# First attention: the order of TensorE's and VectorE's work from a walk through the phase; the sums' transfers on SyncE's queue

**Profile.** How to read it: one execution, slowest core, us unless ns; L and a number is a source line. 1 busy time by engine, 2 the same in 40 slices (tenths; PEclk the granted TensorE clock), 3 DMA queues, 4 the chain that set the end, 5 groups by cost and what they waited for, 6 DMA issues and landing times. The chain is left out here.

```text
span 2887.5 us, 75227 instructions
## 1 busy us (share of the span) xinstructions
PE 2288.2 (79%) x29867; PEld 1516.4 (53%) x29867; DVE 1612.8 (56%) x3766; ACT 1272.9 (44%) x2743; POOL 645.0 (22%) x1060
## 2 busy tenths in 40 slices
PE   4673888888885269999995667999999999983384
PEld 3341344434434269999994332566566665643353
DVE  4595777777753401111113657888777878824743
ACT  0242555555562023333331343666666766760032
POOL 7552233333331711111110000000000000001543
PEclk6786899999996579999997787999999999995587
DMA  4247444444401332342223375242332422205455
GB/s 122 73 146 154 65 69 69 69 69 67 67 21 23 115 108 96 96 154 94 96 93 118 98 219 88 36 73 44 54 59 45 68 47 44 48 15 131 111 165 190
DMA packets 217189, 254.02 MB, mean 88 GB/s; under 512 B 39037, under 2 KB 167373, under 8 KB 216710
## 3 DMA queue, kind: packets, MB, share of 16 engines
q1 hardware_dynamic: 173190, 168.80, 28.3%
q0 software_dynamic: 19776, 44.22, 5.1%
q10 hardware_dynamic: 23872, 36.19, 4.0%
HBM read 276.06 MB, written 87.74 MB: 126 GB/s over the span
## 5 line engine op out<-in xcount | busy, mean ns | idle before, releaser
L1094 ACT ACTIVATE attn_prob<-attn_ps_scores_and_out 128x512 f32<-128x512 f32 (+3 forms) x1792 | 873.7, 556 | 586.7 <-PE attn_ps_scores_and_out L1008 337.4
L788 DVE CUSTOM_DVE_ANT_0 attn_junk<-attn_ps_aux,all_bias_strip 128x1024 bf16<-128x1024 f32 x512 | 610.0, 1222 | 133.2 <-PE attn_ps_aux L769 129.6
L769 PE MATMUL attn_ps_aux<-attn_k_rows,attn_q_rows 96*32 96x512 bf16 (+3 forms) x7168 | 546.1, 374 | 119.6 <-DMA attn_k_rows<-qk_parts 73.4
L1008 PE MATMUL attn_ps_scores_and_out<-attn_q_rows,attn_k_rows 122*32 122x512 bf16 (+4 forms) x7168 | 585.9, 363 | 30.9 <-ACT attn_prob L1094 14.4
L788 DVE CUSTOM_DVE_ANT_0 attn_junk<-attn_ps_aux,attn_mask 128x896 bf16<-128x896 f32 (+7 forms) x512 | 361.4, 752 | 92.6 <-PE attn_ps_aux L769 90.3
L769 PEld LDWEIGHTS attn_ps_aux<-attn_k_rows,attn_q_rows 96*32 96x32 bf16 x7168 | 206.7, 99 | 334.6 <-DVE attn_mx L788 135.5
L1008 PEld LDWEIGHTS attn_ps_scores_and_out<-attn_q_rows,attn_k_rows 122*32 122x32 bf16 (+1 forms) x7168 | 221.5, 97 | 224.6 <-ACT attn_prob L1094 82.1
L1629 ACT ACTIVATE experts_hidden<-experts_ps_hidden,kept_b 128x128 f32<-128x128 f32 x568 | 162.7, 368 | 347.1 <-PE experts_ps_hidden L1582 347.1
L1045 PE MATMUL attn_ps_scores_and_out<-attn_prob,attn_v 128*32 128x256 f32 x4096 | 278.6, 382 | 8.7 <-issue 7.9
L1582 PEld LDWEIGHTS experts_ps_hidden<-experts_xT_tile,experts_w 128*128 128x128 f32 x2272 | 267.5, 194 | 8.1 <-DMA experts_w<-L_ffn_W 4.5
L1582 PE MATMUL experts_ps_hidden<-experts_xT_tile,experts_w 128*128 128x128 f32 x2272 | 267.9, 277 | 4.1 <-DMA experts_w<-L_ffn_W 4.1
(11 more groups left out here) (236 smaller groups left out, 2403.9 us busy)
## 6 DMA issues: line engine op xcount, KB each, us to landing
experts_w<-L_ffn_W ACTq DMA_DIRECT2D x142, 1024.0 KB
qk_parts<-proj_part SPq DMA_DIRECT2D x192, 128.0 KB, 2.4
attn_q_rows<-qk_parts SPq DMA_DIRECT2D x192, 128.0 KB, 4.4
attn_k_rows<-qk_parts SPq DMA_DIRECT2D x192, 128.0 KB, 7.2
v_rows<-proj_v_stage SPq DMA_DIRECT2D x16, 1024.0 KB, 5.2
attn_v<-v_rows SPq DMA_DIRECT2D x32, 512.0 KB, 9.4
combine_y_rows<-y_rows SPq DMA_DIRECT2D x24, 512.0 KB, 8.6
experts_x_tile<-x_rows SPq DMA_DIRECT2D x71, 128.5 KB, 2.1
```

Of the source, the lines that this page charges most:

```text
L769: mm = pe.matmul(cols[c:c + CG, h, k0:k1], qst[g % G][0:PROD, j + h, q:q + CG], kst[g % G][0:PROD, j + h, k0:k1], start=True, stop=True)
L788: ins = dve.tensor_tensor_reduce(junk[:, n % 4, h * w:(h + 1) * w], cols[:, h, 0:w], added, 1.0, NEG, ALU.add, ALU.max, mx[:, g % 2, c + h ...
L1008: mm = pe.matmul(bank[c:c + CG], kst[g % G][0:KS, j, kt * P + c:kt * P + c + CG], qst[g % G][0:KS, j, q0:q1], start=True, stop=True)
L1094: act.activation(prob[:, n % PROB_SLOTS, at:512], psS[:, n % S_SLOTS, at:512], ACT.Exp).then_inc(probs_ready, 1)
```

**Starting point.**

| what | value |
|---|---|
| median of 3 runs | 2882.76 us |
| profiled execution, its own time / span | 2889.28 / 2887.5 us |
| busy, whole span: PE, DVE, ACT, POOL | 79%, 56%, 44%, 22% |
| masks of the first attention, first and last start | 301.8 and 875.6 us |
| stretch 320 to 340 us: PE, DVE, ACT busy of 20 us | 17.43, 15.40, 13.09 |
| stretch 380 to 400 us: PE, DVE, ACT busy of 20 us | 16.70, 15.18, 8.38 |

**Reference program.**

```python
q = _apply_rope(q, cos, sin)
k = _apply_rope(k, cos, sin)
scores = jnp.einsum('bhqd,bhkd->bhqk', q, k) * scale
scores = jnp.where(causal[None, None], scores, -jnp.inf)
attn = jax.nn.softmax(scores, axis=-1)
out = jnp.einsum('bhqk,bhkd->bhqd', attn, v)
out = out.transpose(0, 2, 1, 3).reshape(Bv, Sv, D_MODEL)
return jnp.einsum('bsd,ed->bse', out, Wo)
```

**Patch.** A new class, `Lanes`, steps through the causal phase while building the program. It keeps one clock for each of TensorE, ScalarE, VectorE and GpSimd, with fixed durations for pieces and hops, and picks at each step which TensorE piece comes next; invert and norm are put in VectorE's order once the assumed delay of their transfers has passed. A piece that could start earliest (rounded to 10 ns) is taken; ties go by how far ScalarE's and VectorE's clocks are ahead of TensorE's. The second attention keeps the old rule. In the first attention the fold, store and spread transfers move from GpSimd's queue to SyncE's, behind the loads of q, k and v and ahead of the store of the next maxima. No instruction's shape or count changes.

```diff
+class Lanes:
+    HOP, BACK, FOLD, SPREAD, STORE = 220, 60, 4000, 7000, 2500
+    FEED_ACT, FEED_DVE = 600, 1200
+    def __init__(self, groups, places, units, s_slots, prob_slots, jobs, width, crossed):
+        self.NG, self.places, self.units, self.jobs = groups, places, units, jobs
+        self.s_slots, self.prob_slots, self.width, self.crossed = s_slots, prob_slots, width, crossed
+        self.NS = len(places) // groups
+        self.order = []
+        self.pe = self.act = self.dve = self.pool = 0
+        self.full, self.done, self.cleared, self.summed = [], [], {}, []
+        self.next_move, self.moved = None, {}
+        self.freed, self.negated, self.turned = [], {}, {}
+        self.maxima = self.turns = self.inverts = self.norms = 0
+        self.inverted, self.normed, self.outs, self.last = {}, {}, [], None
+    def pe_time(self, x):
+        kind = x[0]
+        if kind == "score":
+            return max(110, 0.43 * self.width(*x[2:4]))
+        if kind == "pv":
+            return max(250, 1.68 * self.width(*x[2:4]))
+        if kind == "max":
+            qt, j, heads = self.jobs[x[2]]
+            return heads * sum(max(110, 0.43 * min(512, P * (qt + 1) - k)) for k in range(0, P * (qt + 1), 512))
+        return 130 if kind == "turn" else 1750
+    def dve_time(self, x):
+        if x[0] == "max":
+            qt, j, heads = self.jobs[x[2]]
+            return heads * (78 + 1.042 * P * (qt + 1))
+        return 200 if x[0] == "turn" else 620
+    def run_act(self):
+        while True:
+            if self.next_move is not None:
+                p = self.next_move
+                if len(self.summed) <= p:
+                    return
+                self.act = max(self.act, self.summed[p] + self.HOP) + 550
+                self.moved[self.places[p][0:2]] = self.act
+                self.next_move = None
+            n = len(self.done)
+            s, u = divmod(n, self.units)
+            if s == len(self.places):
+                if self.places[-1][0:2] in self.moved:
+                    return
+                self.next_move = s - 1
+                continue
+            if n >= len(self.full):
+                return
+            g, r, kt = self.places[s]
+            if u == 0 and n >= self.prob_slots:
+                p = s - self.prob_slots // self.units
+                if len(self.summed) <= p:
+                    return
+                self.act = max(self.act, self.summed[p] + self.BACK)
+            self.act = max(self.act, self.full[n] + self.HOP) + 60 + 0.83 * self.width(r, kt)
+            self.done.append(self.act)
+            if self.crossed(r, kt):
+                self.pool = max(self.pool, self.act + self.BACK) + 270
+                self.cleared[s] = self.pool
+            if u == self.units - 1 and kt == 0 and s:
+                self.next_move = s - 1
+    def run_sums(self, now):
+        while True:
+            g, n = self.inverts, self.norms
+            if g < self.NG and g <= n and (g, 1) in self.moved and self.moved[g, 1] + self.FOLD <= max(self.dve, now):
+                self.dve = max(self.dve, self.moved[g, 1] + self.FOLD) + 400
+                self.inverted[g] = self.dve
+                self.order.append(("invert", g, 0))
+                self.inverts += 1
+            elif (n < g and self.inverted[n] + self.SPREAD <= max(self.dve, now)
+                  and not (n % 2 == 0 and self.outs)):
+                self.dve = max(self.dve, self.inverted[n] + self.SPREAD) + 1150
+                self.normed[n] = self.dve
+                self.order.append(("norm", n, 0))
+                self.norms += 1
+                if n % 2 == 1:
+                    self.outs = [("out", n // 2, i) for i in range(4)]
+            else:
+                return
+    def choices(self):
+        found, n, p, NJ = [], len(self.full), len(self.summed), len(self.jobs)
+        last = len(self.places) * self.units
+        if n < last:
+            s, u = divmod(n, self.units)
+            g, r, kt = self.places[s]
+            t = self.pe
+            ready = n < self.s_slots or len(self.done) > n - self.s_slots
+            if n >= self.s_slots and ready:
+                t = max(t, self.done[n - self.s_slots] + self.BACK)
+            if s % self.NS == 0 and u == 0:
+                ready = ready and g in self.turned
+                t = max(t, self.turned.get(g, 0) + self.STORE)
+            if ready:
+                found.append((t, ("score", g, r, kt, u)))
+        if p < len(self.places) and len(self.done) >= (p + 1) * self.units:
+            g, r, kt = self.places[p]
+            t = max(self.pe, self.done[(p + 1) * self.units - 1] + self.BACK, self.cleared.get(p, 0) + self.BACK)
+            before = self.places[p - 1][0:2] if kt == 0 and p else None
+            if before in self.moved:
+                t = max(t, self.moved[before] + self.BACK)
+            if before is None or before in self.moved:
+                found.append((t, ("pv", g, r, kt)))
+        begun = self.places[min(n, last - 1) // self.units][0] - (n % (self.NS * self.units) == 0)
+        slot = max(self.pe, self.freed[-2] + self.BACK) if len(self.freed) >= 2 else self.pe
+        g, i = divmod(self.maxima, NJ)
+        more = g < self.NG and g <= begun + 2
+        turn = (max(slot, self.negated[self.turns] + self.BACK), ("turn", self.turns, 0)
+                ) if self.turns in self.negated and self.turns <= begun + 1 else None
+        out = (max(slot, self.normed[2 * self.outs[0][1] + 1] + self.BACK), self.outs[0]) if self.outs else None
+        if turn and turn[0] <= slot:
+            found.append(turn)
+        elif out and (not more or self.last != "out" and out[0] <= self.pe + 100):
+            found.append(out)
+        elif more:
+            found.append((slot, ("max", g, i)))
+        elif turn:
+            found.append(turn)
+        return found
+    def rank(self, choice):
+        t, x = choice
+        if x[0] == "score":
+            need = 0 if self.act - self.pe < self.FEED_ACT else 2
+        elif x[0] == "pv":
+            need = 1
+        else:
+            need = -1 if self.dve - self.pe < self.FEED_DVE else 3
+        return round((t - self.pe) / 10), need, t
+    def take(self, choice):
+        t, x = choice
+        self.order.append(x)
+        self.pe = t + self.pe_time(x)
+        if x[0] == "score":
+            self.full.append(self.pe)
+        elif x[0] == "pv":
+            self.summed.append(self.pe)
+        else:
+            self.last = x[0]
+            self.dve = max(self.dve, self.pe + self.HOP) + self.dve_time(x)
+            self.freed.append(self.dve)
+            if x[0] == "turn":
+                self.turned[x[1]] = self.dve
+                self.turns += 1
+            elif x[0] == "out":
+                self.dve += 1300 * (x[1] % 2)
+                self.outs.remove(x)
+            else:
+                self.maxima += 1
+                if x[2] == len(self.jobs) - 1:
+                    self.dve += 330
+                    self.negated[x[1]] = self.dve
+    def plan(self):
+        total = self.NG * len(self.jobs)
+        while (len(self.summed) < len(self.places) or self.maxima < total or self.turns < self.NG
+               or self.norms < self.NG or self.outs):
+            self.run_act()
+            self.run_sums(self.pe)
+            found = self.choices()
+            if found:
+                self.take(min(found, key=self.rank))
+            elif self.inverts <= self.norms:
+                self.run_sums(self.moved[self.inverts, 1] + self.FOLD)
+            else:
+                self.run_sums(self.inverted[self.norms] + self.SPREAD)
+        return self.order
...
+        if causal:
+            order = Lanes(NG, places, UNITS, S_SLOTS, PROB_SLOTS, jobs,
+                          lambda r, kt: 512 * (r + 1) - max(kt * P, 512 * r), crossed).plan()
+        else:
+            order = even_order()
...
+            def fold_of(eng, g):
+                eng.wait_ge(acc_moved, 2 * (g + 1))
+                if g:
+                    eng.wait_ge(spread, SPREAD * g)
+                fold_sums(eng, g, folded)
+
+            def store_of(eng, g):
+                eng.wait_ge(inverted, g + 1)
+                store_inverse(eng, stored)
+
+            def spread_of(eng, g):
+                eng.wait_ge(stored, 16 * (g + 1))
+                if g:
+                    eng.wait_ge(normed, g)
+                spread_inverse(eng, spread)
...
                     if g == 0 and TURNS == 2:
                         sp.wait_ge(aux_free, aux_no["turn", 0, 1] + 1)
                         store_max(sp, 0, 1, m_in[1][0])
+                    if causal and g:
+                        fold_of(sp, g - 1)
+                        store_of(sp, g - 1)
+                        spread_of(sp, g - 1)
                     for r in range(TURNS if near < NG else 0):
                         sp.wait_ge(aux_free, aux_no["turn", near, r] + 1)
```

(104 more changed lines are left out.)

**Predicted.** TensorE's matmuls in the first attention were taken as the floor, VectorE close behind; of 62.8 us of TensorE's waits, 62.8 x 0.57 = 36 us would return, so 2882.8 - 36 = 2847 us, range 2810 to 2880 us.

**After the run.** Run time went down by 3.1%.

The changed kernel takes 2792.4 us (median of 4 runs, 2788.9 to 2804.03), the kernel before 2882.92 us (4 runs, 2880.83 to 2886.3): a ratio of 0.9692, 95% interval 0.9661 to 0.9723, or 88.8 us less by the ratio (the two medians are 90.5 us apart). The forecast was 2847 us with 2810 to 2880: the right side, but two fifths of the size, and outside the range.

The account below looks back on a forecast made before the run.

Parts of the forecast that it names:

- TensorE was the floor: First attention: TensorE's matmuls bound the time, busy 16.70 to 18.89 of 20 us, with VectorE close behind at 15.18 to 17.61.
- the loss was one of order: First attention: same instructions give ScalarE 8.38 us of work in one stretch, 15.01 in another; only waiting can go.
- its busy time was the floor: First attention: only TensorE's idle time can be won, beyond its busy 16.70 to 18.89 of 20 us.
- 62.8 us of TensorE's waits: TensorE's four largest waits between 320 and 860 us, 31.1 + 14.7 + 9.7 + 7.3 us, taken as what can go.
- a little over half of that would come back: First attention: 36 us of TensorE's 62.8 us of waits won, all reaching the end time.
- The factor 0.57: Share of TensorE's 62.8 us of waits in the first attention expected back, giving 36 us.
- VectorE's waiting at the invert of the folded sums: First attention: 36.5 us in 14 waits, mostly to vanish with the fold issued earlier by SyncE and the invert placed later.
- TensorE's waits for VectorE at the two shared banks: Banks of maxima and outputs, first attention: 53.1 of TensorE's 62.8 us of largest waits are for VectorE there.
- filling gaps: TensorE's order: a score or pv piece goes where a bank is not free, so maxima fill gaps and make none.
- The way to the slower side: First attention: wrong walk times make VectorE or TensorE stand in fixed order; 2902 us, chance of slower by over 0.2% 0.12.
- one added wait of 2.5 us per group: Slower case, first attention: 16 groups add 40 us, with 21 us of gain left, giving 2902 us.
- hold up the store of the next maxima: Slower case: on SyncE's queue the maxima's transfer stands behind the sums', so a score waits; part of the 2902 us case.

**Why the prediction was too small.**

**What the change does to the time, and the main cause.** The change takes 2882.9 us to 2792.4 us because TensorE hardly stands still in the first attention any more: its idle time there went from 100.5 to 34.5 us. The main cause is where the maxima jobs (TensorE's products for the row maxima, which VectorE reads from two shared banks) stand in TensorE's and VectorE's common order, now worked out by a walk through the phase with a duration for each piece. With the sums' transfers on SyncE and only the maxima and their turns (the transposes of the finished maxima) moved to the walk's places, the kernel stood at 0.9794 of the time before (0.9742 to 0.9846), against 0.9953 (0.9935 to 0.9970) with the queue change alone: 1.6%, about 46 of 88.8 us. Each ratio is against the kernel before on the same chip, and a difference of ratios is given in us as that share of 2882.9 us. The rest, in the order in which the parts were added: the queue 13.5 us (ratio 0.9953), pv's places 3 us, which is within the noise (0.9794 to 0.9783), and the places of invert, norm and out 26 us (0.9783 to 0.9692). 13.5 + 46 + 3 + 26 = 88.5. The time between the phase's first and last mask, in one profile of each kernel, gives 16, 37, 12 and 24 us for the same steps, so the maxima are the largest by both and pv's share is between nothing and 12 us.

**These shares hang on the order of adding.** The sums' places gave 26 us with the walk's pieces and cost 1.95% (56 us) with the old ones (2920.5 us, 1.0148 against 0.9953). The queue gave 13.5 us under the old order and 50 us under the walk (2837.2 us, ratio 0.9866, with the transfers back on GpSimd). pv's places with nothing else but the queue gave no gain (0.9998, so 0.45% worse than the queue alone). The change is one schedule, and its parts fit only each other.

**That TensorE was the floor and that the loss was one of order: right.** The same instructions now run in 512 us, not 600. **That its busy time was the floor: wrong.** I took 16.70 to 18.89 busy of 20 us as work that can't shrink. With the same matmuls the recorded busy time fell from 499.5 to 477.5 us. The granted clock rose from 0.95 to 0.97 over the phase: it fell to half eleven times between 320 and 860 us before, three times between 320 and 780 us after. Taken in stretches of 5 us, each one's busy time multiplied by the share of the clock it lacked, that is by estimate 24.5 us before and 11.2 us after, or 13 of the 22 us. The other 9 I can't assign; the ends of matmuls are modelled in the profile, and a gap behind a matmul may partly be counted as busy. No run tells that apart.

**That 62.8 us of TensorE's waits were what could be won, and a little over half of that would come back: wrong, and this is the step that missed.** The 62.8 us were the four largest waits of TensorE between 320 and 860 us. The idle time of the phase was 100.5 us, and 66.0 of it came back, with 22.0 us of busy time that the sum put at nothing. Even all 62.8 us back would have given only 2820 us. The factor 0.57 had no row behind it. Where a list is remade by looking at which bank is free, the waits of all lines move together: over the whole phase the bank wait fell from 31.3 to 2.9 us, the wait for normalised rows from 26.0 to 9.5, and the wait for ScalarE from 12.5 to 2.8. I should have started from the window's idle time less what the ends of the phase keep.

**That most of VectorE's waiting at the invert of the folded sums would vanish, by the earlier fold and an invert placed later in the list: right in the outcome, wrong in the way.** Over the first 14 groups the wait fell from 36.5 to 1.4 us; over the whole phase from 58.8 to 28.9 us, nearly all that is left in the last two groups. The fold does go out earlier: GpSimd issued it 4.9 us after the accumulator had moved (median), SyncE issues it at once. But the walk places the invert earlier in the list, not later: behind step 2 in 14 groups, where it was behind step 4. The transfers on SyncE alone took this wait only from 58.8 to 41.2 us. It also was not the lever that I made it: with the old pacing and twelve instead of five maxima jobs ahead, it fell to 22.5 us in 2 waits, both in the last two groups, and the kernel still stood at 0.9943.

**That TensorE's waits for VectorE at the two shared banks were the larger part (53.1 of the 62.8 us): right**, and the places of the maxima act on them: the wait for a bank of maxima is 22.2 us with the queue change alone, 15.8 with the maxima moved as well and 2.9 in the full change. But I described it as filling gaps, as if more distance or more maxima in reserve would do. Neither does alone: twelve jobs ahead with the old pacing gave 0.9943, the walk's slots with four to seven jobs ahead 0.9974, both together 0.9794. (The twelve jobs did win 12.6 us between the phase's first mask and its last, of the 37.1 us that the walk's places win, and lost 9.3 us in front of it; and the kernel with fewer jobs ahead also had the last two groups and most turns where they were of old.) What is left as reading is that each slot is chosen for the time of the very job in it: the walk books VectorE's time by a job's width, the old rule hands out jobs by count. That is argued from these three runs and not isolated by a run in which only the cost of the jobs is counted; nor did a run move the turns alone.

**The way to the slower side was real.** I gave one added wait of 2.5 us per group a small chance. It did not come in the full change, but the kernel that had the walk's places of invert, norm and out among the old scores, pv and maxima shows it, larger than thought: VectorE stood 106.2 us at the invert in 15 waits, against 41.2 us with the old places, and the time was 2920.5 us (ratio 1.0148). That the sums' transfers on SyncE would hold up the store of the next maxima did not show: in the kernel with the queue change alone the time fell.

**What to carry to other kernels.**

Where two engines share a few banks in one fixed order, look at both sides' waits for each other. Here both were large (VectorE 76.9 us for maxima, TensorE 31.3 us for banks, in 600 us), the order was at fault, and the idle time of the window, not the largest waits, was the pool. An order worked out with each piece's own duration won 66.0 of its 100.5 us, where a larger reserve or the same slots with a smaller one won at most a few us of the kernel's time. Don't transplant one piece's place from such a schedule into another, and move the transfers and the waits that depend on them together.

**What the runs showed that I had not expected.**

A change of place for small instructions can cost more than a queue gives: with the invert (0.35 us) about two steps earlier, and norm and out up to three steps earlier, among the old pieces, the kernel took 1.95% longer than with the queue change alone (2920.5 us), and VectorE's waiting at the inverts grew by 65 us, from 41.2 to 106.2. No run moved the invert alone.

SyncE issues these transfers in less time than GpSimd. The same lines of the trace for the small tile of the sums, whole kernel after (SyncE in the first attention, GpSimd in the second; min/median/max ns):

```profile
L986 SPq DMA_DIRECT2D attn_one_over_sums_rows<-attn_sums_folded x16: 338/339/346, 342.3 to 792.7; - x16
L986 POOL DMA_DIRECT2D attn_one_over_sums_rows<-attn_sums_folded x16: 562/562/610, 1766.5 to 2504.5; - x16
```

In the first attention the store of the inverted sums landed 1.7 us after its issue from GpSimd and 1.4 us from SyncE. The Trainium skill, "DMA: Bandwidth & Descriptors", Specifications, gives a first-byte latency of about 1 us for transfers from GpSimd and about 0.6 us for those from SyncE or ScalarE; this case agrees in direction, with 0.3 us between the landings, which hold more than the first byte. But the larger part of the queue's worth under the walk, 50 us in 16 groups or 3.1 us a group, can't be that: on GpSimd the fold stands behind the masks of step 2 and is issued 5.0 us after the accumulator has moved (median of 16 groups, the walk's order with the transfers on GpSimd); SyncE issues it at once.

The Trainium skill, "Trainium Kernel Development and Optimization", Key Constraints, notes that transfers issued from SyncE, ScalarE and GpSimd all run on the same 16 DMA engines and that several issuers save only issue time. No run here shows which engines a transfer ran on. Here the choice of queue was worth more than issue time: the issue of the store is 0.2 us shorter on SyncE (562 to 338 ns), but the fold goes out 4.9 us sooner, as its queue no longer holds masks in front of it.
